# Attention and shared expert merged tile by tile in straight-line code, with the experts' rows placed in five groups

## Chip, cores and metric

One Trainium2 chip, one core. The metric is the device time of one execution in microseconds (us), the median of several runs. The profile comes from one further execution.

## What is computed

x is 4 x 1024 tokens of 512 values. Two residual blocks follow each other:

```python
x = x + attention(layernorm(x), ctx, ctx, tau, delta)       # 16 heads of 32; 64 context rows per batch
x = x + ffn(layernorm(x))

def ffn(x):
    shared = silu(x @ sh_up_w + sh_up_b) @ sh_down_w + sh_down_b
    scores = softmax(x @ gate_w.T)                            # 8 experts
    w, i = top_k(scores, 2); w = w / w.sum()
    y = sum over the two chosen experts e of w_e * (silu(x @ up_w[e] + up_b[e]) @ down_w[e] + down_b[e])
    return y + shared
```

Scores of attention are q k^T times tau of the batch, plus delta, over the root of 32.

## The kernel before, in words

The 4096 tokens are 32 tiles of 128. Every matmul operand is split into a high and a low float16 part, and each product is three matmuls per 128 rows of contraction (`PRODUCTS`), so a 512-wide product is 12 matmuls. The kernel is written engine by engine: each of SP (DMA issue), ScalarE, GpSimd, VectorE and TensorE has its own stream, in program order, and waits on semaphores. There is a prologue and then three stages. Prologue and stage 1 are one block, stages 2 and 3 a block each; all engines leave a block before the next begins.

Prologue: keys and values of the context, the first eight tiles normalised and transposed, the first Q projections.

Stage 1, attention, a step for each tile t. Batch 0 and batch 3 are written out, batches 1 and 2 are a hardware loop (`batches`, L306). In a step TensorE transposes the probabilities of tile t into `probT_ps` (L875), the normalised rows of tile t-2 (L881), projects the attention output of t-1 (L888), multiplies probabilities and values (L898), transposes an x tile eight ahead (L908), projects Q (L918), transposes the output of t (L926), makes the router's logits of t-2 (L930) and the scores of t+2 (L799). VectorE makes x1 of t-1 in L745, its statistics, and finishes the output of t; both layer norms take their reciprocal square root from a logarithm and an exponential on ScalarE (`guess`) and three small VectorE instructions (`newton`). ScalarE copies from PSUM and writes high halves, GpSimd writes low halves (L557, L581, L552). In each step one 128-row chunk of weights of places 0 to 3 (0 is the shared expert, 1 to 8 the experts) is loaded, scaled and split (L514, L781). Rows x1 and normalised x go to `xrows` in DRAM (L387).

Stage 2, the shared expert, a hardware loop over six tiles at a time (`bodies`, L299). For each tile TensorE transposes the loaded row (`turn`, L1363), makes the up product (48 matmuls, L992) into one of two banks, and the down product (12 matmuls, L1004) into one of two others. ScalarE applies silu (L1012), VectorE splits (L1017, L1019) and adds x1 (L1333). Beside it VectorE does the routing of all 32 tiles once (`pick_first` to `place_pads`, L1228 to L1319), weights of places 4 to 8 are loaded and split, and GpSimd, once the positions are known, copies each tile's routing data beside its row (L1172) and scatters it twice into `sorted_rows` (L1178), where the experts' rows stand one behind the other, each expert filled to a multiple of 256; 14 more scatters fill the padding (L1194).

Stage 3, the routed experts: 39 slots of 256 rows. SP loads a slot transposed (L1417) and its routing data (L1421); TensorE does up (48 matmuls, 256 wide) and down (24, 512 wide), both through the helper at L329; VectorE weighs (L1490); GpSimd adds to the output in DRAM (L1460). The order is up(n+1), down(n).

The few lines that the rest turns on:

```python
def bodies(eng, n, body):                 # L299: first and last written out, the middle a loop
    body(0, True, False)
    with eng.Fori(1, n - 1) as b:
        body(b, False, False)
    body(n - 1, False, True)
...
up_ps = [psum[:, 2 + i, :] for i in range(2)]      # L239: two banks for up, two for down
down_ps = [psum[:, 4 + i, :] for i in range(2)]
```

## Time and profile before

| | us |
|---|---|
| median of 3 runs (lowest to highest) | 1127.05 (1126.34 to 1127.94) |
| profiled execution, its own time | 1127.47 |
| its span, first to last instruction | 1125.9 |
| prologue, to 71.3 | 71.3 |
| attention, 71.3 to 457.9 | 386.6 |
| between attention and shared expert | 15.0 |
| shared expert, 473.0 to 661.9 | 189.0 |
| between shared and routed experts | 42.2 |
| routed experts, 704.1 to 1108.2 | 404.1 |
| tail | 17.7 |

A row of the profile's timeline gives start and duration in us, the engine, the source line, the operation and its operands, and in brackets how long the engine stood idle before it and what released it. PE is TensorE, DVE VectorE, ACT ScalarE, POOL GpSimd. A row of the windows gives the length of a stretch and the busy time of each engine in it.

### The profile page before, as it was taken

How to read it: one execution, taken by the hardware profiler on the slowest of the kernel's cores; microseconds unless marked ns; L12 is line 12 of the kernel's file. 1: busy time of each engine (PE TensorE's matmuls, PEld its weight loads, DVE VectorE, ACT ScalarE, POOL GpSimd, SP SyncE). 2: the span in 40 equal slices, each digit the busy share in tenths (PEclk: the TensorE clock that was granted, in tenths of full speed). 3: DMA queues.
4: the chain of work that ended last, by engine and by line, in shares of the span. 5: the costliest groups of instructions: out<-in, count | busy, mean ns of one | idle time of the engine just before them, and what ended most of it. 6: DMA issues, size and time to landing. Idle time of an engine off the chain costs nothing. (4 is left out here: it accounts for less than half of the span.)

```text
span 1125.9 us, 24360 instructions
## 1 busy us (share of the span) xinstructions
PE 1000.9 (89%) x8570; PEld 663.8 (59%) x8570; DVE 607.0 (54%) x1101; ACT 533.8 (47%) x918; POOL 482.5 (43%) x412
## 2 busy tenths in 40 slices
PE   3889999998999986599999940999999999999995
PEld 2445566565655554367777730776676666666663
DVE  6838998897989676266444420333333333333332
ACT  2358878886887765354545410232333233323221
POOL 3235565665666554225555662133223223323322
PEclk9989999999999998699999985899999999999998
DMA  9002323332332222468999974566666666666654
GB/s 323 33 1 94 123 96 114 121 109 89 116 111 104 95 85 85 160 197 308 357 350 364 354 275 109 97 97 107 106 99 107 105 108 102 102 112 96 107 87 56
DMA packets 154538, 159.37 MB, mean 142 GB/s; under 512 B 100163, under 2 KB 100678, under 8 KB 154310
## 3 DMA queue, kind: packets, MB, share of 16 engines
q1 hardware_dynamic: 132576, 106.36, 31.4%
q0 software_dynamic: 20032, 50.25, 21.2%
q8 instruction: 70, 1.15, 0.4%
q10 hardware_dynamic: 1830, 1.36, 0.4%
q14 instruction: 30, 0.25, 0.1%
HBM read 69.95 MB, written 67.54 MB: 122 GB/s over the span
## 5 line engine op out<-in xcount | busy, mean ns | idle before, releaser
L329 PE MATMUL psum<-arena 128*128 128x256 f16 (+2 forms) x3576 | 589.7, 326 | 42.4 <-DMA arena<-sorted_rows 42.2
L329 PEld LDWEIGHTS psum<-arena 128*128 (+1 forms) x3576 | 349.6, 99 | 258.2 <-issue 51.1
L1460 POOL DMA_INDIRECT out<-arena x78 | 121.0, 1551 | 310.5 <-DVE arena L1490 310.2
L321 PE MATMUL psum<-small,arena 128*128 128x128 f16 x1536 | 114.4, 226 | 59.0 <-POOL arena L552 19.3
L1476 DVE CAST arena<-arena 128x512 f16<-128x512 f32 x78 | 33.3, 427 | 207.2 <-ACT arena L1434 207.2
L321 PEld LDWEIGHTS psum<-small,arena 128*128 128x128 f16 x1536 | 93.0, 101 | 82.4 <-issue 34.1
L1434 ACT ACTIVATE arena<-psum,small 128x256 f32<-128x256 f32 x156 | 65.4, 470 | 159.0 <-PE psum L329 159.0
L1445 ACT ACTIVATE arena<-arena 128x512 f32 x78 | 56.2, 722 | 172.6 <-DVE arena L1490 172.6
L557 POOL TENSOR_TENSOR arena<-arena 128x1024 f16<-128x1024 f32 x32 | 68.1, 2128 | 98.5 <-ACT arena L459 98.5
L1490 DVE SCALAR_TENSOR_TENSOR arena<-psum,arena 128x512 f32<-128x512 f32 x78 | 58.5, 751 | 95.9 <-PE psum L329 92.2
L992 PEld LDWEIGHTS psum<-arena 128*128 128x128 f16 x1536 | 89.7, 97 | 7.1
L992 PE MATMUL psum<-arena 128*128 128x128 f16 x1536 | 92.1, 219 | 0.0
L1004 PE MATMUL psum<-arena 128*128 128x512 f16 x384 | 89.8, 384 | 0.9 <-DVE arena L1333 0.9
L1178 POOL DMA_INDIRECT sorted_rows<-arena x64 | 67.8, 1060 | 36.4 <-POOL arena L1172 25.5
L796 PE MATMUL psum<-arena 128*128 128x256 f32 (+1 forms) x256 | 71.6, 402 | 1.4 <-ACT arena L451 1.1
L581 POOL TENSOR_TENSOR arena<-arena 128x512 f16<-128x512 f32 x32 | 36.9, 1154 | 69.0 <-ACT arena L522 69.0
L1096 ACT ACTIVATE arena<-psum 128x1024 f16<-128x1024 f16 x32 | 32.7, 1022 | 70.2 <-PE psum L321 66.9
L498 ACT ACTIVATE arena<-psum 128x2048 f16<-128x2048 f16 x32 | 59.7, 1864 | 9.2 <-PE psum L321 9.2
L552 POOL TENSOR_TENSOR arena<-arena 128x512 f16<-128x512 f32 x33 | 39.7, 1205 | 51.2 <-ACT arena L438 51.2
L1004 PEld LDWEIGHTS psum<-arena 128*128 128x128 f16 x384 | 36.5, 99 | 40.7 <-issue 2.4
L1478 DVE TENSOR_TENSOR arena<-arena 128x512 f16<-128x512 f32 x78 | 54.0, 692 | 2.7
L1017 DVE CAST arena<-arena 128x512 f16<-128x512 f32 x32 | 14.0, 439 | 72.0 <-ACT arena L1012 71.9
(161 smaller groups left out, 1172.7 us busy)
## 6 DMA issues: line engine op xcount, KB each, us to landing
arena<-in_ffn_w SPq DMA_DIRECT2D x72, 256.0 KB, 3.3
xrows<-arena SPq DMA_DIRECT2D x32, 512.0 KB, 2.6
arena<-xrows SPq DMA_DIRECT2D x64, 256.0 KB, 5.9
arena<-in_x SPq DMA_DIRECT2D x57, 256.0 KB, 3.0
arena<-xrows POOLq DMA_DIRECT2D x32, 256.0 KB, 5.9
out<-arena SPq DMA_DIRECT2D x32, 256.0 KB, 5.5
arena<-in_down_b SPq DMA_DIRECT2D x1, 2304.0 KB, 13.0
arena<-in_x SPq DMA_DIRECT2D x2, 1024.0 KB, 8.8
```

The lines of the kernel that those rows point to most:

```text
L321: last = eng.transpose(dst[:, h, k, :], src_hi_lo[:, h, k * P:(k + 1) * P], ident)
L329: last = eng.matmul(dst, lhs(a, k), rhs(c, k), start=(n == 0), stop=(n == 3 * KB - 1))
L498: act.activation(pT, probT_ps, ACT.Copy).then_inc(pT_ready, 1)
L557: pool.tensor_tensor(phl[:, i, LO, :], prob[:, i, :], phl[:, i, HI, :], ALU.subtract).then_inc(plo_done, 1)
L796: pe.matmul(bank[:, j * 256:(j + 1) * 256], qT[:, qi, g, col:col + P], kblk[:, bass.ds(b, 1), g, :].rearrange("p o n -> p (o n)"), start=( ...
L992: last = pe.matmul(dst[:, m * P:(m + 1) * P], w, eT[:, j, c, k, :], start=(n == 0), stop=(n == 3 * KB - 1))
L1004: last = pe.matmul(dst, hhl[:, j, a, k * P:(k + 1) * P], w, start=(n == 0), stop=(n == 3 * KB - 1))
L1178: pool.indirect_dma_start(out=sorted_rows[:, :], out_offset=bass.IndirectOffsetOnAxis(ap=sc_rows[:, i, D + META + k:D + META + k + 1].bitc ...
L1434: ins = act.activation(shid[:, m, :], sup_ps[n % 2][:, a, i, :], ACT.Silu, bias=upb[:, bass.ds(place * KB + m, 1)], scale=1.0 / WSCALE)
L1445: act.activation(wbias[:, u, :], downb[:, bass.ds(place, 1), :].rearrange("p o n -> p (o n)"), ACT.Copy, scale=slot_meta[:, n % NMETA, u, ...
L1460: pool.indirect_dma_start(out=out[:, :], out_offset=bass.IndirectOffsetOnAxis(ap=slot_meta[:, n % NMETA, u, 0:1].bitcast(U32), axis=0), in ...
L1490: dve.scalar_tensor_tensor(out=sout[:, n % 2, u, :], in0=sdown_ps[u], scalar=slot_meta[:, n % NMETA, u, bass.ds(E + place, 1)], in1=wbias[ ...
```

## The change

Stages 1 and 2 become one block without loops, 43 steps T = 0 to 42 (`STEPS`), written out in full. Step T does what the attention step did for tile T, and the shared expert's work for tile s = T - 10 (`LAG`). Steps 32 to 42 hold shared tiles and what is left of the last attention tiles.

- The shared tile's rows come transposed by a DMA from `xrows` (`load_shared`) instead of through TensorE. Its up and down product share one PSUM bank, `ffn_ps`. Its bias is added by four matmuls of three rows (`up_shared`); that bias is split into three parts on VectorE in step 1. Silu is written as tanh, then z(1 + tanh(z/2)) on VectorE; ScalarE's table of step 1 on is the exponential's, which has tanh too.
- The reciprocal square roots move to GpSimd, as a power of -0.5 (`root`); ScalarE's `guess` and VectorE's `newton` go.
- Transposes of probabilities go into two banks, high and low half, each with its own copy.
- Routing runs in five groups of 8, 8, 8, 4 and 4 tiles at the ends of steps 10 to 34. Each expert has a fixed region of 16 blocks of 256 rows in `sorted_rows`, so a tile can be scattered as soon as its group is placed: one a step from step 14, more in steps 30 to 35. After the last group a table says which block each of the 39 slots reads (`slot_block`); unused slots read a block of zeros. 16 scatters fill padding.
- Weight chunks: places 0 and 1 in steps 0 to 15, places 2 and 3 in steps 34 to 41, the rest (40 chunks) in the routed stage, two with each of slots 0 to 19. In that stage TensorE waits before each up product for the number of chunks that its expert needs, read from a table (`weights_there`).

The matmuls of the routed stage, their order and their tail are as before. The core of the diff:

```diff
-EARLY = 4
+EARLY = 2
+CHUNKS = 2 * KB
+LAG = 10
+STEPS = TILES + LAG + 1
...
+GROUPS = ((0, 8, 10), (8, 8, 18), (16, 8, 26), (24, 4, 30), (28, 4, 33))
+TG = 8
+PICKED_AT = {10: 0, 18: 1, 26: 2, 30: 3, 33: 4}
+FIRST_AT = {11: 0, 19: 1, 27: 2, 31: 3, 33: 4}
+SECOND_AT = {12: 0, 20: 1, 28: 2, 31: 3, 33: 4}
+PLACED_AT = {13: 0, 21: 1, 29: 2, 32: 3, 34: 4}
+DISPATCH_AT = {**{14 + i: (i,) for i in range(16)}, 30: (16, 17), 31: (18, 19), 32: (20, 21, 22, 23),
+               33: (24, 25, 26, 27), 35: (28, 29, 30, 31)}
+CHUNKS_AT = {**{i: (i,) for i in range(EARLY * CHUNKS)}, **{34 + i: (16 + 2 * i, 17 + 2 * i) for i in range(8)}}
+LATE_CHUNKS = 32
+ALL_CHUNKS = PLACES * CHUNKS
...
+        proj_ps, ffn_ps = psum[:, 6, :], psum[:, 7, :]
...
+                def load_shared(s):
+
+                    sp.wait_ge(xrow_stored[s % 2], 16 * (s // 2 + 1))
+                    if s >= NET:
+                        sp.wait_ge(up_done, s - NET + 1)
+                    else:
+                        sp.wait_ge(up_bias_ready, 1)
+                    sp.dma_start_transpose(eT[:, s % NET].rearrange("p h k t -> p (h k) t"),
+                                           xrows_16[s, :, 2 * D:4 * D]).then_inc(eT_landed[s % NET], 16)
+                    if s >= NROW:
+                        sp.wait_ge(y_stored[s % NROW], 16 * (s // NROW))
+                    sp.dma_start(yrow[:, s % NROW, :], xrows[s, :, 0:D]).then_inc(yrow_loaded[s % NROW], 16)
+
+                def store_y(s):
+                    sp.wait_ge(y_done, s + 1)
+                    sp.dma_start(out[s * P:(s + 1) * P, :], yrow[:, s % NROW, :]).then_inc(y_stored[s % NROW], 16)
+
...
+                        act.wait_ge(up_done, s + 1)
+                        act.wait_ge(down_done, s)
+                        act.activation(tanh_f, ffn_ps, ACT.Tanh, scale=0.5 / WSCALE).then_inc(tanh_done, 1)
...
+                def root(dst, var, count, mv_done, eps_done, done):
+
+                    pool.wait_ge(mv_done, count)
+                    pool.tensor_scalar(dst, var, EPS, None, ALU.add).then_inc(eps_done, 1)
+                    pool.wait_ge(eps_done, count)
+                    pool.tensor_tensor(dst, dst, minus_half, ALU.pow).then_inc(done, 1)
...
+                def dispatch(d):
+                    if d + 1 < TILES:
+                        load_row(d + 1)
+                    pool.wait_ge(routed_ready, group_of(d) + 1)
+                    row = sc_rows[:, d % 2, :]
+                    pool.wait_ge(sc_loaded[d % 2], 16 * (d // 2 + 1))
+                    pool.tensor_copy(row[:, D:D + META + TOPK].bitcast(I32), meta[:, d, :].bitcast(I32)
+                                     ).then_inc(meta_copied, 1)
+                    pool.wait_ge(meta_copied, d + 1)
+                    for k in range(TOPK):
+                        pool.indirect_dma_start(
+                            out=sorted_rows[:, :],
+                            out_offset=bass.IndirectOffsetOnAxis(
+                                ap=row[:, D + META + k:D + META + k + 1].bitcast(U32), axis=0),
...
+                    if tile_of(s - 1):
+                        dve.wait_ge(down_done, s)
+                        dve.wait_ge(yrow_loaded[(s - 1) % NROW], 16 * ((s - 1) // NROW + 1))
+                        y = yrow[:, (s - 1) % NROW, :]
+                        dve.scalar_tensor_tensor(out=y, in0=ffn_ps, scalar=1.0 / WSCALE, in1=y, op0=ALU.mult,
+                                                 op1=ALU.add).then_inc(y_done, 1)
...
+                    if tile_of(s):
+                        dve.wait_ge(tanh_done, s + 1)
+                        dve.scalar_tensor_tensor(out=ffn_ps, in0=tanh_f, scalar=1.0, in1=ffn_ps, op0=ALU.add,
+                                                 op1=ALU.mult).then_inc(gated, 1)
+                        dve.wait_ge(gated, s + 1)
+                        dve.tensor_scalar(hhl[:, HI, :], ffn_ps, 0.5 / WSCALE, None, ALU.mult).then_inc(hhi_done, 1)
+                        dve.wait_ge(hhi_done, s + 1)
+                        dve.scalar_tensor_tensor(out=hhl[:, LO, :], in0=ffn_ps, scalar=0.5 / WSCALE, in1=hhl[:, HI, :],
+                                                 op0=ALU.mult, op1=ALU.subtract).then_inc(hidden_split, 1)
...
+                        split_row(route, upb_s[0:3], upb_f[0:3], upb_p[0:3])
+                        dve.tensor_copy(upb3, upb_s[0:3]).then_inc(up_bias_ready, 1)
...
+                def up_shared(s):
+
+                    if s == 0:
+                        pe.wait_ge(up_bias_ready, 1)
+                        pe.wait_ge(wst_split, CHUNKS)
+                    pe.wait_ge(eT_landed[s % NET], 16 * (s // NET + 1))
+                    pe.wait_ge(y_done, s)
+                    for m in range(KB):
+                        cols = slice(m * P, (m + 1) * P)
+                        pe.matmul(ffn_ps[:, cols], upb3[:, cols], ones3, start=True, stop=False)
+                        n = 0
+                        for k in range(KB):
+                            for a, c in PRODUCTS:
+                                n += 1
+                                last = pe.matmul(ffn_ps[:, cols], weights[:, 0, 0, a, k, cols], eT[:, s % NET, c, k, :],
+                                                 start=False, stop=(n == 3 * KB))
...
+                    if tile_of(s):
+                        up_shared(s)
...
+                    if T + TB < TILES:
+                        pe.wait_ge(pTl_ready, T + 1)
+                        x_turn(T + TB, turn_b_ps)
...
+                    if tile_of(q):
+                        pe.wait_ge(x1_done, T)
+                        pe.wait_ge(xT_ready, 4 * (q // KB) + 4)
+                        project_q(q)
...
+                    if tile_of(s):
+                        pe.wait_ge(hidden_split, s + 1)
+                        split_products(pe, ffn_ps, lambda part, k: hhl[:, part, k * P:(k + 1) * P],
+                                       lambda part, k: weights[:, 0, 1, part, k, :]).then_inc(down_done, 1)
...
+                    block_n = sp.value_load(slot_block[0:1, n:n + 1], min_val=0, max_val=JUNK_BLOCK)
...
+                    if n >= 1:
+                        for c in late_chunks(n - 1):
+                            load_chunk(c)
...
+                    for c in late_chunks(n):
+                        act.wait_ge(wstage_loaded[c % 2], 16 * (c // 2 + 1))
+                        act.activation(weights[:, c // CHUNKS, c % CHUNKS // KB, HI, c % KB, :], wstage[:, c % 2, :],
+                                       ACT.Copy, scale=WSCALE).then_inc(wst_hi, 1)
...
+                def weights_there(n):
+
+                    pe.wait_ge(wst_split, pe.value_load(slot_need[0:1, n:n + 1], min_val=2 * CHUNKS,
+                                                        max_val=ALL_CHUNKS))
```

## Rows read from the trace of the kernel before

**Rows 1.** the page: engine busy shares, the granted clock, the chain by line

```profile
PE 1000.9 (89%) x8570; PEld 663.8 (59%) x8570; DVE 607.0 (54%) x1101; ACT 533.8 (47%) x918; POOL 482.5 (43%) x412
...
PEclk9989999999999998699999985899999999999998
...
PE psum L329 36%; DMA arena<-sorted_rows 1%; DMA out<-arena 0%; POOL out L1460 0%; DVE arena L1490 0%; DVEq L1490 0%
```

**Rows 2.** windows by stage: us, PE, PEld, DVE, ACT, POOL busy, clock, DMA, GB/s

```profile
71.34:194.89 123.55, 118.42 (x1089) 73.68 (x1090) 105.21 (x194) 98.01 (x146) 75.34 (x50) 0.97 0.28 97
...
457.94:472.98 15.04, 3.62 (x46) 2.92 (x43) 3.98 (x11) 3.41 (x7) 5.32 (x18) 0.59 0.35 114
...
472.98:661.94 188.96, 185.99 (x2164) 138.46 (x2162) 97.00 (x184) 92.03 (x207) 97.73 (x124) 0.99 0.91 326
...
661.94:704.13 42.19, 0.00 (x2) 0.01 (x1) 0.69 (x1) 0.00 (x0) 17.28 (x23) 0.54 0.45 138
...
704.13:1108.21 404.08, 404.08 (x2785) 273.74 (x2786) 143.58 (x231) 120.73 (x233) 116.24 (x75) 0.99 0.64 101
```

**Rows 3.** timeline of VectorE: start, duration, engine, line; the x1 instructions

```profile
194.89 0.69 DVE L745 SCALAR_TENSOR_TENSOR arena<-psum,arena 128x512 f32<-128x512 f32 x1 [0.25 <-PE psum L329]
...
254.53 0.69 DVE L745 SCALAR_TENSOR_TENSOR arena<-psum,arena 128x512 f32<-128x512 f32 x1 [0.55 <-PE psum L329]
...
270.90 0.69 DVE L745 SCALAR_TENSOR_TENSOR arena<-psum,arena 128x512 f32<-128x512 f32 x1 [4.76 <-PE psum L329]
...
412.30 0.69 DVE L745 SCALAR_TENSOR_TENSOR arena<-psum,arena 128x512 f32<-128x512 f32 x1 [2.21 <-PE psum L329]
...
457.94 0.69 DVE L745 SCALAR_TENSOR_TENSOR arena<-psum,arena 128x512 f32<-128x512 f32 x1 [6.89 <-PE psum L329]
```

**Rows 4.** windows of single attention steps, columns as in rows 2

```profile
218.90:230.68 11.78, 11.45 (x114) 6.97 (x111) 10.39 (x21) 9.47 (x16) 7.12 (x6) 1.00 0.35 114
...
377.92:390.05 12.13, 11.11 (x108) 6.67 (x105) 8.05 (x14) 7.99 (x12) 5.73 (x4) 1.00 0.25 88
...
412.30:422.78 10.48, 8.40 (x96) 5.53 (x93) 7.84 (x15) 7.20 (x12) 5.74 (x4) 1.00 0.27 100
...
433.26:445.17 11.91, 8.44 (x86) 5.85 (x83) 5.49 (x13) 6.43 (x10) 5.72 (x4) 0.71 0.27 92
```

**Rows 5.** the page's costliest groups: TensorE's up and down products, shared expert

```profile
L992 PE MATMUL psum<-arena 128*128 128x128 f16 x1536 | 92.1, 219 | 0.0
...
L1004 PE MATMUL psum<-arena 128*128 128x512 f16 x384 | 89.8, 384 | 0.9 <-DVE arena L1333 0.9
```

**Rows 6.** timeline of TensorE at the loop's jump and in the last steps

```profile
265.00 1.88 PE L321 MATMUL psum<-small,arena 128*128 128x128 f16 x24 [3.22 <-issue]
...
437.39 1.03 PE L321 MATMUL psum<-small,arena 128*128 128x128 f16 x8 [3.44 <-DVE arena L766]
...
453.22 4.68 PE L329 MATMUL psum<-arena 128*128 128x512 f16 x12
```

**Rows 7.** timeline of VectorE and ScalarE: single instructions by kind and size

```profile
173.63 0.69 DVE L764 CAST arena<-psum 128x512 f16<-128x512 f32 x1
...
175.69 0.69 ACT L451 ACTIVATE arena<-psum,small 128x512 f32<-128x512 f32 x1 [0.95 <-PE psum L329]
...
27.36 0.47 DVE L685 SCALAR_TENSOR_TENSOR arena<-arena,small 3x256 f32<-3x256 bf16 x1
...
492.94 0.18 DVE L1250 TENSOR_SCALAR arena<-arena 128x32 f32<-128x32 f32 x1
```

**Rows 8.** last scatter; chain's first load; landing of L387's stores; the bias load

```profile
685.65 0.96 POOL L1178 DMA_INDIRECT sorted_rows<-arena  x1 [0.30 <-issue]
...
698.09 5.91 DMA arena<-sorted_rows
...
DMA to landing us min/median/max: 2.6/2.6/4.3
...
arena<-in_down_b SPq DMA_DIRECT2D x1, 2304.0 KB, 13.0
```

1410 lines of the change are left out of this document (630 added, 780 removed).

## Prediction

> **What bounds the kernel now.** I read the page first, for who is busy, and then its chain of work: TensorE is busy 89% of the span, at full clock in nearly every slice, and the chain's largest part is its matmuls [rows 1]. So time can only come from stretches in which TensorE stands still or works on something that can be dropped. The windows by stage show where these are [rows 2]. Attention from 71.3 to 194.9 us is 118.4 busy of 123.6. The gap between attention and the shared expert (457.9 to 473.0) is 3.6 busy of 15.0. The shared expert is 186.0 busy of 189.0. Then TensorE stands still for the whole of 661.9 to 704.1 (42.2 us), and the routed stage is 404.08 busy of 404.08. The stamps of the x1 instruction (L745), one per tile, give the step of attention [rows 3]: from 194.89 to 254.53 five steps, 11.9 us each. The one with the jump back of the loop takes 16.4, and the last batch slows although its work shrinks (412.30 to 457.94 is four steps, 11.4 each). The windows of single steps say how much of a step is TensorE [rows 4]: 11.45 of 11.78 in the middle, 11.11 of 12.13 in the last batch with a Q projection, 8.40 of 10.48 without one.
>
> **The plan of the sum.** The routed stage keeps its 39 slots and its matmuls. So the question is when its first matmul starts: 704.13 now [rows 2]. I build that moment anew, step by step. I call a step T after the tile whose probabilities it transposes; its L745 stamp belongs to tile T-1, so the stamp 194.89 is step 10, the first that also carries shared tile 0.
>
> **What a merged step costs.** The shared tile brings 48 up matmuls at 92.1/1536 = 0.060 us and 12 down matmuls at 89.8/384 = 0.234, of which 0.216 is streaming [rows 5]: 2.9 + 2.6 us. The four new bias matmuls (3 rows, 128 columns) have no row; at the rate of the 128-column ones they are 0.24, between 0 and 0.3. So 5.7 us. The eight transposes of the shared input leave TensorE (a DMA makes them now): the shared stage took 189.0/32 = 5.9 per tile with them.
>
> **Before step 10.** Step 1 gains a chain of 11 VectorE instructions over 3x512 (the shared bias in three parts) and two clears. The same kind at 3x256 takes 0.47 [rows 7]; at twice the width I take 0.55, 11 of them 6 us. VectorE has about 1 us free in such a step, so 5 us go onto the path. Steps 1 to 9 otherwise stay as they are: the reciprocal square roots go from ScalarE and VectorE to GpSimd with a power, whose cost no row shows. Taken as nothing; the two-sided bound is -2 us (three small VectorE instructions fewer per norm, some 0.2 each [rows 7]) and +1 us a step for nine steps, since VectorE has about 3 us of other work before it needs the second norm's root. Step 10 at 194.9 + 4.7 = 199.6.
>
> **Steps 10 to 29.** TensorE work of a middle step is 11.45 [rows 4] + 5.7 = 17.15. Its stalls vanish, because the up product stands between the attention product and the transposes that wait for VectorE, and the down product at the end waits for a chain that began at least 5 us before. 14 steps (10 to 23): 240.1. Three with Q projection but no transposes of x: (11.11 + 5.7) x 3 = 50.4. Three without either: (8.40 + 5.7) x 3 = 42.3. The loop's jumps go too; one of them cost 4.6 us [rows 3], of which 3.22 is TensorE waiting for "issue" [rows 6]. VectorE has 10.4 us of work in a middle step [rows 4], gains 2.8 (y, gate, two halves at 0.69 [rows 7]) and about 1.2 of routing and loses 1.2, which is well below 17. GpSimd gains a copy and two scatters of 0.96 [rows 8] a step, queued behind its halves of the same step; behind them waits only the residual of the next step. SP gains a transposing load, a row load and a store, some 3 us of issue in a step. Step 30 begins at 199.6 + 332.8 = 532.4.
>
> The Trainium skill (Runtime: NRT & Kernel Launch, Instruction fetch mechanics) says a taken branch breaks the sequential prefetch of instructions and is the reason to unroll. By it each jump would cost something like the 4.6 us; the stamps show only one of the three batch borders dear, and the sum needs no more than that.
>
> **Steps 30 to 41, where cover runs out.** The shared tile's accumulator is one PSUM bank: up(s) waits for y(s-1), and tanh, gate, high half, low half stand between up and down. From rows of like size: up 3.1, tanh 0.69, gate, high and low 0.69 each [rows 7], down 2.75, y 0.69, plus about 0.6 of handing over: 9.9 us for 5.7 of matmul work, with a hole of about 3.1 us before each down. Steps 30 and 31 still have 5.4 us of attention and end with that hole: 13.6 each. Step 32 has a projection, transposes and the gate product: 12.1. Step 33 is 9.9 plus routing group 4 (17 small instructions at about 0.22, by the 0.18 of a 32-wide one [rows 7]; 2.9 us of it lie beside down): 10.8. Step 34 has 44 such instructions and two weight halves, about 11.5 us on VectorE ahead of the next y, which down covers to 2.9: 18.5. Steps 35 to 41: 7 x 9.9 = 69.3. Sum 137.9, so 670.3. Each of these steps also loads two weight chunks: SP asks for them after VectorE has split the two before, about 6 us ahead of the tanh that queues behind their conversion on ScalarE, so a landing of 3 to 4 us costs nothing, one over 6 shows in full. The 2.3 MB of down biases leave in step 33 and take 13.0 [rows 8]; whatever lies behind them on SP's queue, the next shared tile first, has the 18.5 us of step 34.
>
> **The clock in these steps.** In the step from 412.30 TensorE idles about 2 us at a stretch and the granted clock stays 1.00 [rows 4]. In the step after it idles 3.44, comes back with eight transposes in 1.03 and shows 0.71 for the step; in the next one twelve 512-wide matmuls take 4.68 where 2.6 is usual [rows 6]. The hole of 3.1 us lies nearer to the 3.44. A down product at 1.2 GHz, the lower of the clock's two levels, costs 2.5 us more than at 2.4. I take two in three of the twelve steps to lose 2.0 on average: +16. Bounds: nothing, and 3.4 in each step, 41.
>
> **The border.** The stamp counts from a point 3.2 us into a step (the projection precedes it), the last y does not: 670.3 + 16 - 3.2 = 683.1. Then y 0.7, its store and landing 0.35 + 2.6 [rows 8], the turn of blocks 0.5, the load of a slot number 0.5, the first transposing load and the wait 6.0 [rows 8]: 694 against 704.1. The 11.5 us from the last scatter (685.65 + 0.96) to the first load (698.09) [rows 8] go, because the scatters and 16 pads end beside steps 35 to 41.
>
> **The routed stage.** Two weight chunks come with each of slots 0 to 19. ScalarE has some 7 us free of 10.4 and VectorE 6.7 [rows 2], and the transposing load of a slot is issued some 8 us before it is needed and lands in 5.9 [rows 8], so they cost nothing on TensorE. If that cover were gone it would be about 1.4 us for each of 20 slots. TensorE's extra register load and the wait on it, once a slot, have no row: between 0 and 0.3 us x 39 = 12, taken as 1, as a slot has one such load already and its matmuls stand without a break [rows 2]. The tail stays.
>
> Sum: 1125.9 - 10.0 + 1.0 = 1116.9 of span, and the profiled run's own time lay 1.57 above its span and 0.4 above the median: 1118.5.
>
> The Trainium skill (DMA: Bandwidth & Descriptors, Latency and other measured facts) gives transposing loads 261 GB/s, by which a shared tile of 256 KB would need 1.0 us. The trace has 5.91 us for the first 512 KB. The sum would be the same by both, as the load has a step's time, except that the border would shrink by some 3 us.
>
> **Rivals.** (a) The clock holds in the tail: no 16 us, 1102.5. For it speaks that the holes are shorter than 3.44. (b) The tail loses it throughout: single accumulator, hole, half clock. 41 instead of 16: 1143.5, slower than before; it decides from 2.1 us of loss a step (8.6 + 16 over 12). Against it: the two slow steps of the trace lost 1.4 and 2.3 against 10.48. (c) The wait on a register stops TensorE's run-ahead in each slot, 0.3 x 39: 1130. Against it: one register load a slot costs nothing now. (d) Merged steps do not fill: GpSimd with root, dispatch and subtractions in one queue, or the row loads behind it, holds x1 or the second norm by 0.6 us in each of 20 steps: 1130. (e) The change does not do what it says: the scatters or the late weight chunks still stand after the last shared tile. Then the hole of 42 us stays in part, at 20 us about 1130.
>
> **How the numbers follow.** Forecast 0.46, (a) 0.22, (b) 0.12, (c) 0.06, (d) 0.09, (e) 0.05. The forecast's own range is 1110 to 1127. The range over the cases is 1100 to 1140: it takes in (a), (c), (d), (e) and most of the bounds of the clock, and leaves out (b)'s end. A measurement tells 0.2% (2.3 us) from no change. Faster: (a), and 0.40 of the forecast, with a little of (d): 0.63. Same: 0.09. Slower: 0.28.
>
> **What would show it.** L745 stamps 17.2 us apart from step 10 to 23; stand-still of TensorE before each down in steps 33 to 41 of about 3 us and the granted clock there; first routed matmul at 694; slots 10.4 us apart. If middle steps exceed 18 us or slots 10.6, the step of the sum that says "hidden" was wrong; if the clock is 1.00 in the tail, (a).

## The result, and the profile after

The changed kernel takes 1178.28 us (median of 4 runs, 1171.96 to 1179.98), the kernel before 1126.69 beside it: 1.0448 times as long, 95% interval 1.0405 to 1.0491. The forecast was 1118.5, the range 1100 to 1140. So the time is 52 us over the kernel before, 60 over the forecast and 38 over the end of the range. The profiled execution took 1171.96, with a span of 1170.2: it is the fastest of the four, 6 us under their median. Every position below is in a profiled execution.

The page of the changed kernel, busy shares and granted clock, against [rows 1]:

```profile
PE 1024.7 (88%) x8450; PEld 664.2 (57%) x8450; DVE 669.0 (57%) x1146; ACT 463.5 (40%) x705; POOL 519.4 (44%) x522
...
PEclk9988998999899999999998799799999999999998
```

TensorE has 120 matmul records fewer and is busy 24 us longer. The mean granted clock over the execution is 0.961, against 0.958 before, so the clock as a whole is no lower; it is low in other slices. The windows by stage of the changed kernel, columns as in [rows 2] (length; busy time of PE, PEld, DVE, ACT, POOL; clock, DMA share, GB/s), are steps 1 to 9, 10 to 23, 24 to 26, 27 to 29, step 30 to the first routed matmul, the routed stage up to its last up product, and the rest:

```profile
87.56:221.90 134.34, 109.41 (x973) 66.17 (x970) 105.42 (x142) 79.19 (x106) 81.18 (x98) 0.92 0.29 96
221.90:482.68 260.78, 249.17 (x2444) 162.57 (x2442) 197.24 (x324) 130.85 (x177) 149.46 (x165) 0.98 0.46 136
482.68:534.12 51.44, 51.39 (x502) 33.00 (x500) 30.51 (x44) 22.57 (x32) 28.30 (x30) 1.00 0.49 140
534.12:581.79 47.67, 44.94 (x496) 30.54 (x493) 39.20 (x82) 20.22 (x28) 28.39 (x30) 1.00 0.49 143
581.79:742.36 160.57, 98.87 (x924) 62.01 (x925) 73.81 (x188) 28.67 (x47) 73.46 (x93) 0.88 0.71 220
742.36:1152.92 410.56, 405.50 (x2785) 272.91 (x2786) 167.65 (x271) 144.18 (x274) 120.83 (x75) 0.99 0.75 125
1152.92:1170.20 17.28, 5.16 (x24) 2.13 (x22) 2.25 (x3) 0.72 (x1) 4.80 (x4) 0.74 0.45 61
```

Laid beside the sum of the forecast, which is for the span (1116.9, so 53 us are missing here):

| stretch | forecast | measured | difference |
|---|---|---|---|
| up to step 10 | 199.6 | 221.9 | +22.3 |
| steps 10 to 23 | 240.1 | 260.8 | +20.7 |
| steps 24 to 26 | 50.4 | 51.4 | +1.0 |
| steps 27 to 29 | 42.3 | 47.7 | +5.4 |
| step 30 to the first routed matmul | 161.6 | 160.6 | -1.0 |
| routed stage | 405 | 410.6 | +5.6 |
| tail | 17.7 | 17.3 | -0.4 |

The loss is in two places above all: in steps 1 to 9, of which the forecast said that they stay as they are, and in a few of the merged steps. The tail of shared tiles, over which the forecast's rivals were made, came out as forecast in its total. How far such positions vary from one execution to the next is seen in two runs described below, without late chunks and with them on GpSimd's queue, whose code is the changed kernel's up to the routed stage: steps 1 to 9 take 134.8 to 134.9 us there (134.3 here), steps 10 to 23 262.8 (260.8), and from the start of step 24 to the last shared sum 253.8 (249.9). So differences of up to 4 us between positions of single executions say nothing where the tail is in them.

The start of the x1 instruction (L1014, L745 before; [rows 3]) is called the stamp of a step, and shows which merged steps are long. Timeline of VectorE in the changed kernel, the stamps of steps 10, 13, 14, 24 and 30:

```profile
221.90 0.69 DVE L1014 SCALAR_TENSOR_TENSOR arena<-psum,arena 128x512 f32<-128x512 f32 x1 [0.32 <-PE psum L371]
...
277.49 0.68 DVE L1014 SCALAR_TENSOR_TENSOR arena<-psum,arena 128x512 f32<-128x512 f32 x1
...
300.62 0.68 DVE L1014 SCALAR_TENSOR_TENSOR arena<-psum,arena 128x512 f32<-128x512 f32 x1
...
482.68 0.69 DVE L1014 SCALAR_TENSOR_TENSOR arena<-psum,arena 128x512 f32<-128x512 f32 x1 [2.79 <-PE psum L371]
...
581.79 0.68 DVE L1014 SCALAR_TENSOR_TENSOR arena<-psum,arena 128x512 f32<-128x512 f32 x1
```

From 277.49 to 300.62 is 23.1 us. Around it, from step 10 on, the steps take 17.7, 19.2, 18.6, 23.1, 18.4, then six of 17.5 or 17.7. In steps 11, 12 and 13 the first and second expert of a group and its places are computed. The step with the places is long again for the next two groups, at 21 (22.6) and 29 (18.3 instead of 14.7). The steps with the experts are not: 19 and 20 take 17.5. They differ from 11 and 12 by the weight chunk that steps 0 to 15 carry as well; no run separates that. A plain merged step takes 17.5 (17.15 forecast).

**What TensorE waits for.** Timeline of TensorE in the changed kernel, from steps 2, 3, 7, 14 and 35:

```profile
109.60 4.65 PE L371 MATMUL psum<-arena 128*128 128x512 f16 x12 [6.39 <-DVE arena L1014]
...
130.21 4.44 PE L371 MATMUL psum<-arena 128*128 128x512 f16 x12 [3.00 <-ACT arena L496]
...
186.25 5.28 PE L371 MATMUL psum<-arena 128*128 128x512 f16 x12 [3.00 <-ACT arena L496]
...
300.85 0.26 PE L1177 MATMUL psum<-small,arena 3*128 3x128 bf16 x1 [5.54 <-DVE arena L1004]
...
657.25 0.26 PE L1177 MATMUL psum<-small,arena 3*128 3x128 bf16 x1 [10.01 <-DVE arena L1004]
...
666.31 4.45 PE L371 MATMUL psum<-arena 128*128 128x512 f16 x12 [2.87 <-DVE arena L1048]
```

Four different causes. At 109.60 it is the bias split of step 1, which held VectorE. At 130.21 and 186.25 it is ScalarE's copy of the turned x (L496), needed by the first Q projection of a block of four tiles; it now stands in ScalarE's queue behind the copy of the second norm. At 300.85 the up product waits for the sum of the shared tile before (L1004), which VectorE makes only after the routing chain. And at 666.31 it is the hole before the down product that the forecast had (3.1 us there). The two waits of 3.00 us are paid twice: twelve matmuls that take 2.76 us at full clock take 4.44 and 5.28 behind them.

**What VectorE does at the end of step 13.** Timeline of VectorE in the changed kernel:

```profile
288.46 1.48 DVE L748 TENSOR_SCALAR arena<-arena,small 128x512 f32<-128x512 f32 x1 [0.77 <-POOL small L617]
289.87 0.15 DVE L917 TENSOR_TENSOR arena<-arena 128x8 f32<-128x8 f32 x1
...
290.70 1.16 DVE L921 TENSOR_TENSOR arena<-arena 128x8 f32<-128x8 f32 x1
291.90 0.23 DVE L922 TENSOR_TENSOR arena<-arena 128x64 f32<-128x64 f32 x1
292.16 1.84 DVE L923 TENSOR_TENSOR arena<-arena 128x64 f32<-128x64 f32 x1
...
297.54 0.17 DVE L946 CAST arena<-arena 128x8 int32<-128x8 f32 x1
297.62 1.22 DVE L754 TENSOR_REDUCE small<-psum 128x16 f32<-128x1024 f32 x1
```

and of GpSimd in the same us:

```profile
288.40 1.27 POOL L709 TENSOR_TENSOR arena<-arena 128x512 f32<-128x512 f32 x1
290.68 1.15 POOL L609 TENSOR_TENSOR arena<-arena 128x512 f16<-128x512 f32 x1 [1.02 <-ACT arena L489]
...
292.62 1.28 POOL L694 TENSOR_TENSOR arena<-arena 128x512 f32<-128x512 f32 x1
```

The chain is 7.8 us long (289.87 to the end of L946 at 297.71), and the next maximum, the shared sum and x1 come after it. Beside it stands something that the forecast did not have: a product over 128x8 that takes 0.15 to 0.17 us takes 1.16 when GpSimd starts an instruction over 128x512 at the same moment, and ends when that ends. L923 at 292.16 ends with GpSimd's at 293.9. The first norm (L748) has a mean of 1.44 us over its 23 instances, 0.66 before: 22 of them lie beside GpSimd's addition over 128x512 (L709) and take 1.48 or 1.49, the one that doesn't takes 0.55.

### The profile page after: what moved, and what is told of

It is laid out like the page before. It is cut to its first block and busy times, and to the rows that moved or that the text cites. A ratio compares the mean times of both kernels' runs of the same rounds, so it can differ in the third digit from the quotient of the medians.

```text
span 1170.2 us, 23449 instructions
## 1 busy us (share of the span) xinstructions
PE 1024.7 (88%) x8450; PEld 664.2 (57%) x8450; DVE 669.0 (57%) x1146; ACT 463.5 (40%) x705; POOL 519.4 (44%) x522
## 5 line engine op out<-in xcount | busy, mean ns | idle before, releaser
L371 PE MATMUL psum<-arena 128*128 128x256 f16 (+2 forms) x3960 | 690.0, 334 | 62.9 <-DVE arena L1048 35.3
L371 PEld LDWEIGHTS psum<-arena 128*128 128x128 f16 (+1 forms) x3960 | 386.1, 99 | 331.0 <-issue 49.5
L1182 PEld LDWEIGHTS psum<-arena 128*128 128x128 f16 x1536 | 90.2, 100 | 9.1
L360 PE MATMUL psum<-small,arena 128*128 128x128 f16 x768 | 60.3, 223 | 20.0 <-POOL arena L609 19.7
L1095 PE MATMUL psum<-arena 128*128 128x256 f32 x256 | 71.6, 402 | 5.6 <-ACT arena L502 5.3
L360 PEld LDWEIGHTS psum<-small,arena 128*128 128x128 f16 x768 | 50.5, 100 | 38.1 <-issue 23.0
L1043 DVE SCALAR_TENSOR_TENSOR psum<-arena,psum 128x512 f32<-128x512 f32 x32 | 22.3, 697 | 73.9 <-ACT arena L579 73.9
L609 POOL TENSOR_TENSOR arena<-arena 128x512 f16<-128x512 f32 x32 | 38.4, 1203 | 46.5 <-ACT arena L489 46.5
L1177 PE MATMUL psum<-small,arena 3*128 3x128 bf16 x128 | 29.1, 227 | 30.5 <-DVE arena L1004 30.5
L754 DVE TENSOR_REDUCE small<-psum 128x16 f32<-128x1024 f32 x32 | 39.0, 1218 | 25.8 <-PE psum L1098 25.7
```

Of the source, the lines that this page charges most:

```text
L360: last = eng.transpose(d[:, h, k, :], src_hi_lo[:, h, k * P:(k + 1) * P], ident)
L371: last = eng.matmul(dst, lhs(a, k), rhs(c, k), start=(n == 0), stop=(n == 3 * KB - 1))
L754: dve.tensor_reduce(rowmax[:, i % 2, :], s3, AX.X, ALU.max).then_inc(max_done, 1)
L1095: pe.matmul(bank[:, j * 256:(j + 1) * 256], qT[:, qi, g, col:col + P], kblk[:, b, g, :], start=(j == 0), stop=False, skip_group_check=True)
L1182: last = pe.matmul(ffn_ps[:, cols], weights[:, 0, 0, a, k, cols], eT[:, s % NET, c, k, :], start=False, stop=(n == 3 * KB))
```

## The experiments

All times are medians of runs beside the kernel before on the same chip; since that reads 1125 to 1128 from one comparison to the next, the ratios are what to compare with the changed kernel's 1.0448 (1.0405 to 1.0491). A dispatch is GpSimd's copy of a tile's routing data and its two scatters. The last shared sum is the last instance of y (L1004), at 732.57 in the changed kernel; the border is what lies between it and the first routed matmul. Theory A and theory B are those of the expectation just quoted.

**ScalarE's order.** The copy of the turned x back ahead of the second norm's copy:

```diff
+                    if T + TB < TILES:
+                        x_turned(T + TB, turn_b_ps)
                     if tile_of(T - 1):
                         act.wait_ge(ln2_done, T)
...
-                    if T + TB < TILES:
-                        x_turned(T + TB, turn_b_ps)
```

> ScalarE's copy of the turned x is put back ahead of the copy of the second norm's high half, as in the kernel before; nothing else differs from the changed kernel. Theory A (the copy's place in ScalarE's queue makes the holes of steps 3 and 7): TensorE's 3.00 us idle before the query projection at 130.21 and 186.25 go, and with them the twelve matmuls at half clock behind them; the stamps 3 to 4 and 7 to 8 (17.1 and 18.1 us) come down to 13 or 14, and 2 to 3 and 6 to 7 stay near 14.1; the first ten steps shorten by 8 to 10 us, the merged steps by 0 to 4: 1172 becomes about 1162. Theory B (VectorE's chain up to the second norm is what is late, and ScalarE's order only shows it): the idle time comes back before the turning of the low halves or before the next maximum, the first ten steps shorten by less than 3 us, and the time stays within 1169 to 1178.

Measured: 1168.42 us, ratio 1.0389 (1.0352 to 1.0426). Steps 3 and 7 take 12.4 us (17.1 and 18.1), ordinary early steps 12.0 (12.4), and the stamp of step 10 comes at 207.2, 14.7 us sooner. Timeline of VectorE in this run:

```profile
207.18 0.68 DVE L1014 SCALAR_TENSOR_TENSOR arena<-psum,arena 128x512 f32<-128x512 f32 x1
```

Theory A holds there, and by more than it said: from stamp 1 to 10 it is 14.0 us less, the other 0.7 lie in the prologue. But the last shared sum comes at 727.6 against 732.6: some 10 us are given back, in later steps that take longer (11 with 20.5 for 19.2, 31 with 19.1 for 13.2). The time misses the 1162 of theory A, and its interval overlaps the changed kernel's: the ratios alone leave open how much of the time it was.

**The bias split.** Its ten instructions spread over steps 3 to 7:

```diff
-                        route(dve.tensor_scalar(upb_f[0:3], upb_f[0:3], WSCALE, None, ALU.mult))
-                        split_row(route, upb_s[0:3], upb_f[0:3], upb_p[0:3])
-                        dve.tensor_copy(upb3, upb_s[0:3]).then_inc(up_bias_ready, 1)
...
+                    if 4 <= T <= 6:
+                        split_part(route, upb_s[0:3], upb_f[0:3], upb_p[0:3], T - 4)
```

> The ten small VectorE instructions that split the shared up bias into three rows leave step 1 and are spread over steps 3 to 7 (1, 3, 3, 3 and 1 of them); the clearing of the second zero row stays in step 1. Theory A (the chain in step 1 delays the maximum of the next tile, and TensorE then stands 6.39 us and runs on at half clock): the stamp interval 1 to 2 falls from 21.3 to about 14, the steps 4 to 6 grow by under 0.5 us each, so the stamp of step 10 comes 5 to 8 us sooner and the time is about 1166. Theory B (steps 4 to 6 have no slack on VectorE either): the interval 1 to 2 falls but steps 4, 5 and 6 grow by 1.5 to 2.5 us each, and the time stays within 1170 to 1178.

Measured: 1176.82 us, ratio 1.0452 (1.042 to 1.0484). The first interval falls from 21.3 to 12.5, and steps 2 to 7 grow to 15.9, 17.1, 14.4, 14.7, 17.3, 17.0; the stamp of step 10 is 222.7. Theory B: what is put into those steps lengthens them. VectorE is busy only 105.4 of 134.3 us in steps 1 to 9 of the changed kernel, so the mean shows room that the moved instructions did not find.

**The placement.** Places of the first three groups one step later:

```diff
                         weigh(PLACED_AT[T])
-                        place_pairs(PLACED_AT[T])
+                        if PLACED_AT[T] > 2:
+                            place_pairs(PLACED_AT[T])
+                    if PLACED_AT.get(T - 1, 3) < 3:
+                        place_pairs(PLACED_AT[T - 1])
```

> For the first three groups the placement (about 14 of the 23 small VectorE instructions) moves one step later, to steps 14, 22 and 30; the weights stay where they are. Theory A (VectorE's step is overfull by the routing chain at its end, which delays the next maximum and the shared expert's sum, so TensorE stands 5.5 us before the shared up product and runs it at half clock): the intervals 13 to 14, 21 to 22 and 29 to 30 (23.1, 22.6, 18.3) come down to 18 to 19 and each next one grows by 0.5 to 1.5: about 9 us less, 1163. Theory B (no slack at all on VectorE in a merged step: each instruction adds its own duration): the sum of each pair of intervals stays as it is, 40.6, 40.1 and 34.6, and the time stays within 1170 to 1178.

Measured: 1167.79 us, ratio 1.0388 (1.0348 to 1.0428). The pairs of steps sum to 39.3, 36.0 and 29.4 against 41.5, 40.9 and 34.6: 12 us less in all, theory A for the steps. The time is 1167.79 where it said 1163, with an interval that overlaps the changed kernel's. Part is lost again: the step from 31 to 32 takes 21.7 for 13.2, because GpSimd's dispatches, now a step late, stand before the last root, for which VectorE waits 5.70 us at 594.75.

**The turning banks.** High halves and second norm into one bank, low halves, x and output into the other, so that the first transposes wait for less:

```diff
-                        pe.wait_ge(oT_ready, T)
                         for r in range(PAIRS):
-                            ins = pe.transpose(turn_a_ps
+                            ins = pe.transpose(turn_b_ps
```

> The two turning banks change roles: high halves of the probabilities, and the second norm, into the second bank; low halves, x and the attention output into the first. So the first transposes of a step no longer wait for ScalarE's copy of the attention output of the tile before; only the low halves do. Theory A (that wait is the price of the shared bank): ordinary early steps fall from 12.39 to 11.8 to 12.0 us, TensorE's wait of 1.1 us before the first transposes halves, steps 1 to 9 shorten by 3 to 5 us in all, merged steps by nothing, as the down product covers it: 1168. Theory B (ScalarE's copy is the last of a fixed chain, whatever waits for it): 1.1 us stand before the low halves or the projection instead, the early steps stay at 12.3 to 12.4 and the time within 1170 to 1178.

Measured: 1194.77 us, ratio 1.0609 (1.0566 to 1.0651); early steps take 14 to 17.6 us. Neither theory: x and the output share a bank now, so the output's transposes wait in each step for the x copy, which still stands behind the second norm. With the x copy first (the combined run below) these steps are 12.0, as without the exchange. So the exchange gives nothing. The wait of 1.1 us for ScalarE's copy of the output is the x copy's place once more, since the x copy stands ahead of it: in steps 4, 5, 8 and 9 TensorE waits 1.11 or 1.12 us for it in the changed kernel and 0.20 in the run with the x copy first, with the banks as they were.

**The routed stage.** Without the late chunks, and with their loads on GpSimd's queue:

```diff
-                return [c for c in (LATE_CHUNKS + 2 * n, LATE_CHUNKS + 2 * n + 1) if c < ALL_CHUNKS]
+                return []
```

> Leaves out the loading, copying and splitting of the 40 late weight chunks, and lets every slot use the weights of one of the three experts that are there by then (so the sums of experts 4 to 8 are wrong); TensorE's wait for a count that is read from a register goes with them. Theory A (the late chunks cost the routed stage its 5 gaps and nothing else: SyncE is held by their waits, so the next slot's transposing load is issued late and lands late): the 39 slots run without the gaps, the stage shrinks from 410.6 to 405 to 406 us, and the transposing loads are issued in 2.0 us each. Theory B (the routed stage is slowed all along by the chunks' traffic, 0.14 us a slot): the slots while chunks are loaded get shorter as well, under 10.35 us each, and the stage comes to less than 404. Before the routed stage nothing changes: last shared sum at 732 to 736.

The first minus lines are SP's, the plus lines GpSimd's, after the slot's scatters:

```diff
-                    if n >= 1:
-                        for c in late_chunks(n - 1):
-                            load_chunk(c)
...
+                    for c in late_chunks(n + 1):
+                        load_chunk(c)
```

> The loads of the late weight chunks move from SyncE's queue to GpSimd's, issued after the slot's second scatter; amount, time and splits stay. Theory A (a transposing load that stands behind a chunk's wait on SyncE makes the gaps): no gap over 0.3 us, stage 405.5 to 406.5 us, time about 1168 to 1173. Theory B (the traffic of the chunks itself makes the transposing loads slow, wherever it is issued): transposing loads still take over 4 us to issue and up to 8 to land, 3 to 6 gaps of 0.5 to 1.4 us remain, stage 409 to 412, time unchanged. Theory C (the wait on a count read from a register makes them): as B for the gaps, but the transposing loads land early.

Measured: 1169.80 us, ratio 1.0365 (1.0344 to 1.0387), and 1172.26, ratio 1.0399 (1.0378 to 1.0421). Timeline of TensorE in the changed kernel, the first two of six rows that make up the stage:

```profile
742.36 39.57 PE L371 MATMUL psum<-arena 128*128 128x256 f16 x264 [9.83 <-DMA arena<-sorted_rows]
783.16 52.31 PE L371 MATMUL psum<-arena 128*128 128x256 f16 x360 [1.24 <-issue]
```

and in the run with the loads on GpSimd's queue, where one row holds it all:

```profile
749.21 408.85 PE L371 MATMUL psum<-arena 128*128 128x256 f16 x2808 [11.01 <-DMA arena<-sorted_rows]
```

From the first to the last matmul of the stage the changed kernel takes 415.7 us, with five gaps of 5.0 in all; the two runs take 408.4 and 408.9 with none. So theory A, 7 us (the expectations' 405 to 406 counted to the last up product, as the table above does). The register wait is still in the second of them, and it cost nothing that could be measured there (408.9 against 408.4, and 409.3 in the kernel before). What does it is SP's order. Timeline of SP in the changed kernel before the gap at 781.9:

```profile
773.04 0.93 SPq L1300 DMA_DIRECT2D arena<-in_ffn_w  x2
774.68 6.23 SPq L1308 DMA_TRANSPOSE arena<-sorted_rows  x1
```

SP waits for the split of an old chunk, issues two chunk loads at 773.04, and only then the next slot's transposing load, which lands after the slot was due. The time from such an issue to the landing, least, median and greatest, in the changed kernel, without late chunks, and with them on the other queue:

```profile
DMA to landing us min/median/max: 4.0/5.5/8.4
```

```profile
DMA to landing us min/median/max: 4.0/4.1/4.4
```

```profile
DMA to landing us min/median/max: 3.9/4.6/6.6
```

**GpSimd's roots.** Three runs: the roots left out; the roots computed but read by nobody; and, with the roots as they were, another GpSimd instruction left out, for which only the store of the row waits:

```diff
-                        root(rstd2, mv2[:, 1:2], T, ln2_mv, ln2_eps, ln2_rstd)
...
+                dve.memset(rstd2, 1.0).then_inc(ln2_rstd, 1)
```

> Leaves out GpSimd's inverse roots of both norms (adding the small constant, then the power): both factors are a constant 1, so the norms only subtract the mean. Theory A (GpSimd's root stands on the chain to the second norm, at 0.8 to 1.2 us a step): steps 3 to 10 shorten by 0.3 to 1 us each, the holes of steps 3 and 7 by about 1 us, the placement steps 13, 21 and 29 by 1 us each, ordinary merged steps stay 17.5: step 10 at 214 to 218 instead of 221.9, time 1162 to 1168. Theory B (VectorE has other work in that time and TensorE waits for other things): step 10 within 2 us of 221.9, time 1170 to 1178.

```diff
-                        root(rstd2, mv2[:, 1:2], T, ln2_mv, ln2_eps, ln2_rstd)
+                        root(spare_root[:, 0:1], mv2[:, 1:2], T, ln2_mv, ln2_eps, spare_done)
```

> As the run without roots both norms use the constant 1, but GpSimd computes the roots of every tile all the same, into cells that nobody reads. Theory A (what the roots cost is VectorE's wait for them): the time is that of the run without roots, 1156 to 1161, step 10 at 215 to 218. Theory B (what they cost is GpSimd's own time and the slowing of VectorE beside it: low halves of the probabilities and of x come later): the time is near the changed kernel's, 1170 to 1178, step 10 at 219 to 222.

```diff
-                        pool.tensor_tensor(x1, x1, shb_b, ALU.add).then_inc(xrow_ready, 1)
+                        pool.wait_ge(x1_done, T)
+                        pool.tensor_copy(spare_cell, minus_half).then_inc(xrow_ready, 1)
```

> Leaves out GpSimd's addition of the shared expert's down bias to x1 (1.26 us a tile, 128x512); a copy of one cell stands in its place, and only the store of the row waits for it. Theory A (VectorE's instructions on SBUF are held while GpSimd's large ones run, so each microsecond of GpSimd's time beside them costs): the mean of VectorE's first norm (0.55 us undisturbed, up to 1.5 in the changed kernel) falls, ordinary early steps take 11.9 to 12.2 instead of 12.4, step 10 comes at 217 to 220, steps 12 and 13 lose up to 0.5 us each, the time is 1164 to 1171. Theory B (GpSimd costs only where something waits for its results, and nothing waits for this one): the early steps stay at 12.4, the time within 1171 to 1178.

Measured: 1158.22 us, ratio 1.0267 (1.0248 to 1.0286) without roots; 1170.78, ratio 1.0389 (1.0359 to 1.0419) with unread roots; 1171.82, ratio 1.0438 (1.0401 to 1.0476) without the addition. The costliest groups, both norms on VectorE (instances, busy us and mean ns, idle time before). The changed kernel:

```profile
L1040 DVE TENSOR_SCALAR arena<-arena,small 128x512 f32<-128x512 f32 x32 | 33.6, 1049 | 2.8 <-POOL small L617 2.8
L748 DVE TENSOR_SCALAR arena<-arena,small 128x512 f32<-128x512 f32 x23 | 33.1, 1440 | 19.4 <-POOL small L617 19.4
```

Without roots:

```profile
L744 DVE TENSOR_SCALAR arena<-arena,small 128x512 f32<-128x512 f32 x23 | 21.0, 913 | 0.3
L1037 DVE TENSOR_SCALAR arena<-arena,small 128x512 f32<-128x512 f32 x32 | 18.7, 584 | 0.0
```

With unread roots:

```profile
L1048 DVE TENSOR_SCALAR arena<-arena,small 128x512 f32<-128x512 f32 x32 | 33.6, 1050 | 0.0
...
L754 DVE TENSOR_SCALAR arena<-arena,small 128x512 f32<-128x512 f32 x23 | 12.5, 542 | 0.3
```

Without the addition:

```profile
L749 DVE TENSOR_SCALAR arena<-arena,small 128x512 f32<-128x512 f32 x23 | 12.6, 546 | 19.3 <-POOL small L618 19.3
```

The whole of the roots is worth 20 us by the medians (the difference of the ratios, 0.018 of 1126) and 13 between the profiled executions (1171.96 and 1159.12): theory A of that run for the steps, with step 10 at 216.0. Not waiting for the roots gives 0.6% of the time, with overlapping intervals; the other 1.2%, some 14 us (12 between the profiled executions), comes back only when GpSimd does not compute them. The timeline of one early step shows how. GpSimd's low halves of the probabilities and VectorE's second norm in the changed kernel:

```profile
155.06 2.13 POOL L621 TENSOR_TENSOR arena<-arena 128x1024 f16<-128x1024 f32 x1
156.38 1.10 DVE L1040 TENSOR_SCALAR arena<-arena,small 128x512 f32<-128x512 f32 x1
```

and without roots:

```profile
150.01 2.13 POOL L614 TENSOR_TENSOR arena<-arena 128x1024 f16<-128x1024 f32 x1 [1.38 <-ACT arena L508]
152.94 0.54 DVE L1037 TENSOR_SCALAR arena<-arena,small 128x512 f32<-128x512 f32 x1
```

With the roots ahead of them in GpSimd's queue the low halves lie beside the norm, without them they are over before it starts; the early step falls from 12.4 to 11.8, and with unread roots it stays at 12.4. So theory B of that run. The third run shows the same from the other side. VectorE never waits for the addition, yet without it the first norm falls from 1440 to 546 ns and steps 11 and 12 from 19.2 and 18.6 to 17.5 and 17.7. Early steps stay at 12.4 and the time differs by no more than its interval, against theory A: VectorE is slowed by GpSimd's mere activity, but this costs time only in steps with routing, where VectorE is the one that is late (steps 13 and 21 come down by 0.9 and 1.0 too). Since the routing is in place in this run, the excess of steps 11 and 12 needs both, the routing and the slowed norm.

**The routing chain.**

```diff
                     if T in SECOND_AT:
-                        pick_second(SECOND_AT[T])
+                        n = GROUPS[SECOND_AT[T]][1]
+                        dve.memset(picks16[:, 0:n], 0.0).then_inc(picked, 1)
```

> Leaves out VectorE's routing chains: first and second expert, weights and places of all five groups are not computed (a small clearing stands where each handed on its result; every token is scattered to two fixed rows, and the slot tables are still computed, from empty counts, with all slots at one expert). The tile steps are otherwise the changed kernel's. Theory A (the 45 to 60 small instructions of a group, at the end of VectorE's steps, delay the next maximum and with it TensorE): intervals 11 to 15 (17.7, 19.2, 18.6, 23.1, 18.4) and the same of the second and third group come down to 17.5 each, the stands of 31 to 34 shrink, steps 10 to 24 take 245 to 247 instead of 260.8, and the last shared sum comes 25 to 35 us sooner, 703 to 713. Theory B (those steps are long because of the dispatches and of GpSimd's work beside them): steps 10 to 24 still take over 253, the last shared sum comes at 720 or later.

Measured: 1156.87 us, ratio 1.0259 (1.0226 to 1.0291). Window of steps 10 to 23 of this run, columns as above:

```profile
224.40:470.60 246.20, 246.00 (x2444) 160.19 (x2442) 171.72 (x252) 130.43 (x177) 149.07 (x165) 1.00 0.49 143
```

TensorE is busy 246.0 of 246.2 and every step takes 17.5 to 17.7, as theory A said; VectorE has 25.5 us less to do there and 14.6 come back. (They are not all the routing's alone: steps 11 and 12 come down as far without the addition, as above.) The last shared sum comes at 709.4, 23 us sooner. Of that the border gives back 12.5: the first routed matmul waits for the sorted rows until 731.71, since GpSimd issues its last scatter only at 714.0 (723.4 ended the scatters of the changed kernel). Its chain of dispatches was the next to be late.

**Versions with the work in other places.** First four mends at once and the chunk loads on GpSimd's queue:

> Five edits in one: x copy first on ScalarE, the bias split spread over steps 3 to 7, placement of the first three groups one step later, the turning banks exchanged, the late chunks on GpSimd's queue. Theory A (the extra time is ScalarE's queue order and VectorE's overfull steps; each alone gave 3 to 15 us up to step 10 or in a placement step, and the exchange of banks and the spreading lost only because the x copy came late): step 10 at 196 to 203, steps 10 to 24 in 250 to 256, last shared sum at 705 to 715, routed stage 406, time 1138 to 1150. Theory B (what is won before step 24 is given back by the tail, as in the runs with one edit): last shared sum at 720 to 730, time 1158 to 1168.

Measured: 1154.52 us, ratio 1.023 (1.0186 to 1.0275); step 10 at 211.9, steps 10 to 23 in 258.1, last shared sum at 717.8. Worse than theory A at each point. Up to step 10 it is in part the bias split, which still costs its time in steps 4 and 5 (14.4 and 14.7 for 12.0). Then the bias split ahead of the first maximum, and the last groups drawn out; then also the roots early:

> The whole kernel with its work in other places: x copy first on ScalarE; the split of the shared up bias ahead of the first maximum, where VectorE stood 11.75 us; places of the first three groups one step later; the last two groups' picks, places, slot tables and pads one thing per step up to step 38, dispatches moved behind them; late chunks on GpSimd's queue; turning banks as in the changed kernel. Theory A (the routing chain and the bias split are the cost, and there is room for them elsewhere): step 10 at 198 to 201, steps 10 to 24 in 256 to 259, last shared sum at 692 to 700, time 1126 to 1136. Theory B (room is nowhere, as in the run with the bias split spread): the prologue grows by 5 to 9 us, step 10 stays over 205, last shared sum over 708, time 1142 to 1152.

> As the run with the work spread, and the statistics of the coming x tile are taken ahead of the second norm on VectorE, with their root right behind the other root on GpSimd, so that the first norm no longer waits for it (0.8 to 1.0 us a step). Theory A (the wait for the root of the first norm is on the chain): early steps fall from 12.0 to 11.6 to 11.8, steps 12 and 13 lose 0.8 us each, 4 to 9 us less than the run with the work spread. Theory B (the second norm now comes 0.9 us later and that chain is the longer one): the holes of steps 3 and 7 grow and the time is the same or up to 4 us more.

Measured: 1162.69 us, ratio 1.0329 (1.0298 to 1.0361), and 1148.36, ratio 1.0178 (1.0139 to 1.0217). In both the first stamp stays at 87.1 and 87.2 with the bias split before it, so in the prologue it is free; step 10 comes at 202.1 and 204.9. The first of the two missed both its theories: the steps came near theory A (steps 10 to 23 in 260.7), but the last shared sum at 710.5 and a time over theory B's 1152. The early roots bring steps 11 and 12 from 20.5 to 17.5 each and give 14 us by the medians, more than the 4 to 9 expected, and 7 between the profiled executions; step 2 grows from 13.5 to 17.9, as theory B had it. Both wait at the border. Timeline of TensorE, the first routed matmuls of the one and of the other (rows of the whole stage):

```profile
736.82 408.33 PE L371 MATMUL psum<-arena 128*128 128x256 f16 x2808 [26.40 <-DMA arena<-sorted_rows]
```

```profile
728.22 409.41 PE L371 MATMUL psum<-arena 128*128 128x256 f16 x2808 [23.54 <-DMA arena<-sorted_rows]
```

A dispatch took GpSimd 6 to 8 us in the tail, because with two row buffers the next row's load waits for the scatter before the last to land. With four buffers, and the routing of the tail in smaller pieces:

```diff
-        sc_rows = att(2 * RBUF).rearrange("p (i n) -> p i n", i=2)
+        sc_rows = [sc_two[:, 0, :], sc_two[:, 1, :], late_row[:, 0, :], late_row[:, 1, :]]
...
+PLACE_AT = {14: ((0, 0),), 15: ((0, 1),), 22: ((1, 0),), 23: ((1, 1),), 30: ((2, 2),), 33: ((3, 2),), 36: ((4, 2),)}
```

> Whole kernel, built on the run with early roots: the places of the first two groups in two halves over steps 14 and 15, 22 and 23; from step 34 on the routing chain runs ahead of the gate, where VectorE waits 4.6 to 5.9 us for the tanh, and the slot tables and pads in step 37; GpSimd has four row buffers from tile 16 on, so a scatter no longer waits for the one before the last; in steps 2 and 6 the q copy comes ahead of the second norm's. Theory A (the wait of 23.5 us at the border is GpSimd's row of dispatches, 6.9 us each, because of two buffers; the tail's steps of 13 to 16 are the routing behind the gate): border 9 to 12, steps 34 to 38 at 10.3 to 12, last shared sum at 690 to 697, time 1118 to 1130. Theory B (the dispatches are bound by something else): border over 18, time 1136 to 1146.

Measured: 1128.37 us, ratio 1.0031 (1.0009 to 1.0052), theory A: the last scatter is issued at 674.5 instead of 707.4, and the border is 12.45 us, no longer set by the scatters. Its profiled execution took 1135.52, the slowest of ten. Windows of this run for steps 1 to 9 and 10 to 23:

```profile
87.20:200.70 113.50, 103.61 (x977) 63.11 (x973) 99.81 (x132) 78.77 (x105) 83.44 (x98) 1.00 0.33 109
200.70:447.30 246.60, 245.91 (x2438) 160.07 (x2438) 184.90 (x325) 131.37 (x178) 144.25 (x157) 1.00 0.46 138
```

Step 10 comes at 200.7 (199.6 forecast), 14 merged steps take 246.6 with the whole routing in them. So the 50 us were in the order of the work, not in the work. The last shared sum, at 701.0, is later than the 690 to 697 expected. In this execution more of the tail ran at the low clock: from the stamp of step 32 to the last shared sum it is 129.4 us at a granted clock of 0.82, and 122.0 at 0.89 in the changed kernel. Part of that is chance, as the changed kernel's code took 124.5 and 124.6 at 0.85 in the two runs on the late chunks. The last run filled the hole before the down products, with a second bank (the expectation lists four smaller moves that came with it):

```diff
+        def ffn_bank(s):
+            return psum[:, 0, :] if s >= TWO_FROM and s % 2 else psum[:, 7, :]
...
+                    if s >= TWO_FROM and tile_of(s + 1):
+                        up_shared(s + 1)
                     if tile_of(s):
                         pe.wait_ge(hidden_split, s + 1)
```

> As the run with the best spread, and from step 33 on the shared expert's products use two banks in turn (a scores bank is free by then), so the up product of the next tile stands ahead of the down product of this one and fills the wait for the tanh and the gate; the turned tile is loaded one step earlier, the tanh comes ahead of the chunk copies, the routing behind the gate; the dispatches of steps 31 and 32 are moved so that the last root is not behind three of them. Theory A (the tail's steps of 10.3 us are the 2.87 us stand ahead of each down product and the half clock behind it): steps 33 to 41 take 6.5 to 8 us each, the last shared sum comes at 668 to 680, the border is set by GpSimd's last scatters (675 before), first routed matmul at 685 to 697, time 1100 to 1114: under the kernel before. Theory B (the tail is bound by the transfers, whose share was 0.76 there: 16 chunks, nine turned tiles, rows and scatters): steps over 8.5 us, time 1115 to 1130.

Measured: 1119.04 us, ratio 0.994 (0.9922 to 0.9959): 0.6% faster than the kernel before, little, but the interval leaves out 1. The time lies in theory B's range, the last shared sum (666.5) and the first routed matmul in or before theory A's. Its window from the stamp of step 32 to the last shared sum:

```profile
572.20:667.20 95.00, 73.91 (x683) 48.16 (x680) 57.21 (x153) 18.93 (x32) 59.21 (x78) 0.89 0.98 316
```

and its first routed matmuls:

```profile
692.18 28.16 PE L379 MATMUL psum<-arena 128*128 128x256 f16 x192 [25.67 <-DMA arena<-sorted_rows]
```

The stretch shrinks from 129.4 to 95.0 us, so the single bank with its hole was most of the bound, theory A, though the bank's share is not separate from the other moves'. But the DMA share is now 0.98, steps 36 to 41 take 7.2 to 10.1 us, and step 35 takes 15.1, where TensorE waits 6.37 for its transposed rows: theory B has set in behind it. GpSimd's last scatter (issued at 670.8) holds the border, and TensorE stands 25.67 us before 692.18, where it stood 12.45. So of the 34 us in the tail the border takes back 13, and the two profiled executions are 21 apart. The medians are only 9 apart: the one profile is the slowest of ten executions, the other, with 1114.32, the fastest of six.

## Why the prediction was wrong, step by step

- **"Steps 1 to 9 otherwise stay as they are": the first step that failed, 14 of the 22 us up to step 10.** It looked at the cost of each instruction and not at ScalarE's order. The change moved the copy of the turned x behind the copy that waits for the second norm, and two holes of 3.00 us with half clock behind them came of it. With the order of before, steps 1 to 9 take 14.0 us less.
- **The bias split, forecast 4.7 us, measured 9.8** (the interval of 21.3 against 11.5 in the kernel before). The estimate of 0.55 an instruction was low: eleven of them took 8.5 us, most 0.41 to 0.74, but one 1.01, and two 1.62 and 1.64 beside GpSimd. VectorE's free microsecond was not there either.
- **The roots on GpSimd, "taken as nothing", with a bound of +1 us in nine steps.** They cost 20 us by the medians, 13 between the profiled executions, of which 7 lie in steps 1 to 9. The bound was too small because it held only the wait, 0.77 us, and for nine steps; the greater part is that GpSimd's other instructions come later and lie beside VectorE's. What ScalarE and VectorE saved by giving them up was not measured by itself.
- **"VectorE ... well below 17", "its stalls vanish" for steps 10 to 23: failed, 14.6 of the 20.7 us.** The sum had 13.2 us for VectorE in a step, with the routing as 1.2 of it, and measured are 14.1 (197.2 over 14). But the routing is not spread: it comes as chains of 3 to 8 us at the end of single steps, ahead of the maximum, the shared sum and x1 of the next. The mean fits into the step, as the last two versions show; the lump does not. The other 6.1 us are 0.44 in each step (246.2 over 14 is 17.59, for 17.15), a term of the sum that was too small: without the routing chain TensorE is busy 246.0 of the 246.2.
- **Steps 24 to 29**: 51.4 for 50.4 held; 47.7 for 42.3 has the third placement (3.6 us) and 14.7 for 14.1 in the plain steps.
- **The tail: the total right, in part by luck.** 160.6 for 161.6. The last six steps take 10.3 for 9.9, the hole is 2.87 for 3.1, step 34 took 19.4 for 18.5. That no more than a part of the down products met the low clock was right too, but the term was 16 us and what it stood for is nearer to 9 or 10: four of the twelve, in steps 30, 32, 33 and 35, took 4.2 to 5.3 instead of 2.76 (4.45 at 666.31, 2.76 from 678.29 on), and one up product, behind the stand of 10.01 us, took 2.4 more. The rest of the 16 was filled by small excesses elsewhere, such as the 0.4 in each of the last six steps, which ran at full clock. From the last shared sum to the first matmul it was 9.8 us for the 11 forecast; it was nearer to its rival (e) than the forecast knew, as the last scatter ended 9 us before the last shared sum.
- **"They cost nothing on TensorE", of the late chunks: failed, 5.6 to 7 us.** The forecast took the landing of a transposing load as 5.9 and its issue as 8 us ahead, and did not ask where in SP's queue the issue now stands. The bound given for a lost cover (1.4 a slot, 20 slots) was met in five gaps of 0.5 to 1.4. The register's wait, taken as 1 us, cost nothing that could be measured.
- **Two slips that change nothing.** The last line adds the 1.57 but leaves out the 0.4 of its own words: 1118.1, not 1118.5. And the step with 0.71 is not the one after that from 412.30, but the second after it (from 433.26).

The rows of the table add up to the 53 us of the span. The bullets overlap and do not: the roots and the x copy's place act on the same early steps, and the roots and the routing on the same merged ones. The other 6 us of the miss are the distance of the profiled execution from the median, and no stretch of a profile shows them; the granted clocks of the four executions, 0.961 for the fastest and 0.958 to 0.949 for the others, fall as the times rise.

Of the rivals, (d) had the place and the mechanism: merged steps that do not fill, with GpSimd's queue and the second norm in it. It was priced at 0.6 us in 20 steps and given 0.09, and it left out VectorE's own chain, which was the larger part in the merged steps. The rivals with most of the chance were about the clock in the tail, a stretch whose total came out right.

## What to carry to other kernels

When two stages are merged, write down for each engine the order of its instructions in a step and what each one waits for, and price the lumps in the step where they fall: a mean load of 14 of 17 us hid a chain of 8. An instruction that is moved behind another wait takes on that wait for all who need it, as ScalarE's copy and SP's transposing load did. And a gain found in one stretch has to be followed to the end: in four of the versions, the fastest among them, part of it was given back at the border to GpSimd's scatters.

## What the runs showed of the hardware that was not expected

- Some instructions of VectorE and GpSimd slow each other when both work on SBUF. One of VectorE over 128x8 took 1.16 us instead of 0.17 beside one of GpSimd over 128x512, and ended with it. Of the changed kernel's norms over 128x512 the three that lay beside none of GpSimd's larger instructions took 0.54 to 0.55 us, the others 0.83 to 1.13 (second norm) and 1.48 to 1.49 (first). The other way round, GpSimd's addition over 128x1 took 0.57 to 0.68 in the 16 of 55 cases where it lay beside an instruction of VectorE on SBUF, and 0.22 to 0.26 in the others; GpSimd's own addition over 128x512 took 1.26 to 1.28 in all 32 tiles. VectorE's instructions that read PSUM showed nothing of it: the maximum took 1.19 to 1.23 in all 32 tiles, 7 of them beside GpSimd. Nor did the norms' statistics, which read SBUF (0.68 to 0.70 in all tiles, 3 of them beside GpSimd).
- A power of a 128x1 column on GpSimd took 0.57 or 0.58 us in all 55 cases.
- A transposing load of 512 KB was issued in 1.3 to 2.4 us and landed in 4.0 to 4.4 when its queue carried only such loads and small ones. With two plain loads of 256 KB ahead of it in the queue its issue took up to 6.2 and its landing up to 8.4. With the same loads on another queue the landing was 6.6 at most in one run, 7.3 to 8.1 in the later versions, and none left a gap. The Trainium skill (DMA: Bandwidth & Descriptors, Latency and other measured facts) gives 261 GB/s for transposing loads, 2.0 us for this size; the least from issue to landing in these runs is 3.9.
- Where the scatters were the last thing of their block, the next block's first load was issued 12.3 us after the last of them (670.80 + 0.96 to 684.11 in the last run, and the same in the three others that waited there), against 11.5 in the kernel before [rows 8].
